# Turning t on VectorE and ScalarE instead of TensorE, in a kernel that multiplies by a 5120x5120 matrix and its transpose

## The edit

The even half of t stays in PSUM, ScalarE copies the odd half to `tT_sb`, VectorE adds the two into `tT_sb` and transposes it by 32x32 blocks in place. ScalarE then copies the blocks to all four quadrants of `t_rep` with eight copies of 32x512, and with four copies of 32x256 picks each quadrant's own part for `sum_rest` (`t_own`). In the last panel `t_rep` is another buffer, in memory of a set that is no longer needed. `turn_t` and `fold` are gone from TensorE and GpSimd, the ten copies from VectorE. What waited for `turn_t` now waits for the last quadrant matmuls (`main_done`).

```diff
-            def take_tT(p):
+            def take_odd(p):
                 act.wait_ge(t_summed, t_count(p, t_order(p)[-1]))
                 if p:
-                    act.wait_ge(t_turned, p)
-                nc.scalar.activation(tT_sb[:, :].rearrange("d (b q c) -> d b q c", b=SUB, c=Q),
-                                     tT_ps[p % 2][:, :].rearrange("d (q b c) -> d b q c", b=SUB, c=Q), ACT.Copy).then_inc(tT_ready, 1)
-
-            def take_quads(p):
+                    act.wait_ge(reps_ready, p)
+                nc.scalar.activation(tT_sb[:, :], tT_ps[p % 2][D:2 * D, :], ACT.Copy).then_inc(odd_taken, 1)
+
+            def repeat_t(p):
 
                 act.wait_ge(t_turned, p + 1)
-                if p:
-                    act.wait_ge(reps_ready, (NQ - 1) * p)
-                nc.scalar.activation(t_rep[:, 0, :], tq_ps[:, 0:SUB * D], ACT.Copy).then_inc(quads_ready, 1)
+                if p == LAST:
+                    act.wait_ge(main_done, MAIN_TILES * (LAST - 1))
+                    act.wait_ge(rest_summed, LAST)
+                elif p:
+                    act.wait_ge(main_done, MAIN_TILES * p)
+                for a in range(NQ):
+                    for dh in range(DH):
+                        last = nc.scalar.activation(reps(p)[a * Q:(a + 1) * Q, :, dh * Q:(dh + 1) * Q],
+                                                    tT_sb[dh * Q:(dh + 1) * Q, :].rearrange("c (k d) -> c k d", d=Q), ACT.Copy)
+                last.then_inc(reps_ready, 1)
+                act.wait_ge(reps_ready, p + 1)
+                for a in range(NQ):
+                    part = slice(a * Q, (a + 1) * Q)
+                    last = nc.scalar.activation(t_own[part, :, :], reps(p)[part, a * SUB:(a + 1) * SUB, :], ACT.Copy)
+                last.then_inc(own_ready, 1)
...
             for p in range(PANELS):
-                take_tT(p)
                 if p == 0:
-                    take_quads(0)
-                move(p)
-                if p:
-                    take_quads(p)
+                    move(0)
+                    take_odd(0)
+                    repeat_t(0)
+                elif p < LAST:
+                    take_odd(p)
+                    move(p)
+                    repeat_t(p)
+                else:
+                    take_odd(LAST)
+                    repeat_t(LAST)
+                    move(LAST)
...
-            def repeat_t(p):
-                dve.wait_ge(quads_ready, p + 1)
-                for a, to in ((0, 2), (2, 0)):
-                    last = nc.vector.tensor_copy(t_rep[to * Q:(to + 2) * Q, 2, :], t_rep[a * Q:(a + 2) * Q, 0, :])
-                last.then_inc(reps_ready, 1)
-                for s in SHIFTS[2:]:
-                    for a in range(NQ):
-                        q = shifted(a, s)
-                        last = nc.vector.tensor_copy(t_rep[a * Q:(a + 1) * Q, s, :], t_rep[q * Q:(q + 1) * Q, 0, :])
-                    last.then_inc(reps_ready, 1)
+            def turn_t(p):
+                dve.wait_ge(odd_taken, p + 1)
+                nc.vector.tensor_tensor(tT_sb[:, :], tT_ps[p % 2][0:D, :], tT_sb[:, :], ALU.add).then_inc(t_added, 1)
+                dve.wait_ge(t_added, p + 1)
+                nc.vector.transpose(tT_sb[:, :], tT_sb[:, :]).then_inc(t_turned, 1)
...
             for p in range(PANELS):
                 for g in range(2 * SET_GROUPS):
                     turn(p, g)
+                    if p == 0 and g == 2:
+                        turn_t(0)
                 if p:
-                    turn_rest(p)
-                    repeat_t(p)
-                else:
-                    repeat_t(p)
-                    turn_rest(p)
+                    turn_t(p)
+                turn_rest(p)
...
-            def turn_t(p):
-                pe.wait_ge(tT_ready, p + 1)
-                if p:
-                    pe.wait_ge(quads_ready, p)
-                for b in range(SUB):
-                    last = nc.tensor.matmul(tq_ps[:, b * D:(b + 1) * D], tT_sb[:, b * P:(b + 1) * P], fold[:, :],
-                                            start=True, stop=True)
-                last.then_inc(t_turned, 1)
...
             for p in range(LAST):
                 sum_rest(p)
                 sum_main(p)
-                turn_t(p + 1)
                 if p + 2 < PANELS:
                     for g in t_order(p + 2):
                         sum_t(p + 2, g)
```

More of the change, by code:

```diff
@@ L51, in gnn_layer_kernel @@
     SHIFTS = (0, 2, 1, 3)
+    MAIN_TILES = 2 * NQ
+    DH = D // Q
     ctx = ExitStack()
@@ L68, in gnn_layer_kernel @@
         e_sb = sb("e_sb", [P, ALL_BLOCKS, D])
-        tT_sb = sb("tT_sb", [P, W])
-        t_rep = sb("t_rep", [P, NQ, SUB * D])
+        tT_sb = sb("tT_sb", [D, W])
+        t_rep = sb("t_rep", [P, NQ * SUB, D])
+        t_own = sb("t_own", [P, SUB, D])
         ident = sb("ident", [P, P])
-        fold = sb("fold", [P, D])
         diag_sb = sb("diag_sb", [P, ALL_BLOCKS])
@@ L83, in gnn_layer_kernel @@
         tT_ps = [pb(f"tT_ps{k}", [P, BANK]) for k in range(2)]
-        tq_ps = pb("tq_ps", [P, BANK])
+        spare_ps = pb("spare_ps", [P, BANK])
         x_in = [sem(f"x_in{u}") for u in range(PAIRS)]
@@ L92, in gnn_layer_kernel @@
         ident_ready = sem("ident_ready")
-        fold_ready = sem("fold_ready")
         c_ready = sem("c_ready")
@@ L110, in gnn_layer_kernel @@
         t_summed = sem("t_summed")
-        tT_ready = sem("tT_ready")
+        odd_taken = sem("odd_taken")
+        t_added = sem("t_added")
         t_turned = sem("t_turned")
-        quads_ready = sem("quads_ready")
         reps_ready = sem("reps_ready")
+        own_ready = sem("own_ready")
+        main_done = sem("main_done")
         turned = sem("turned")
@@ L119, in gnn_layer_kernel @@
         rest_summed = sem("rest_summed")
-        main_summed = sem("main_summed")
         hT_act = sem("hT_act")
@@ L176, in gnn_layer_kernel, with reps @@
         hT_last = FREE[:, 8 * BANK:9 * BANK]
+        last_rep = FREE[:, 9 * BANK:11 * BANK].rearrange("c (k d) -> c k d", d=D)
+        def reps(p):
+            return last_rep if p == LAST else t_rep
         def ego_work(k):
@@ L204, in shifted @@
             return (a + s) % NQ
-        ring = (tT_ps[0], tT_ps[1], tq_ps, h_ps[0], h_ps[1], h_ps[2], h_ps[3], h_ps[4])
+        ring = (tT_ps[0], tT_ps[1], spare_ps, h_ps[0], h_ps[1], h_ps[2], h_ps[3], h_ps[4])
         def centred_ps(k):
@@ L240, in load_set @@
                 if n >= SETS:
-                    sp.wait_ge(t_turned, (n - SETS) // 2 + 2)
+                    sp.wait_ge(main_done, MAIN_TILES * ((n - SETS) // 2 + 1))
                 for k in range(SET_GROUPS):
@@ L277, in _ @@
                                base=0, pattern=[[-1, P]], channel_multiplier=1).then_inc(ident_ready, 1)
-            pool.wait_ge(ident_ready, 1)
-            pool.tensor_tensor(fold[:, :], ident[:, 0:D], ident[:, D:P], ALU.add).then_inc(fold_ready, 1)
             for u in range(PAIRS):
@@ L307, in _ @@
             pool.wait_ge(moved_pool, moved)
-            pool.wait_ge(t_turned, LAST)
+            pool.wait_ge(main_done, MAIN_TILES * (LAST - 1))
             pool.memset(c_blk, 0.0).then_inc(pstep, 1)
@@ L388, in _ @@
             for p in range(PANELS):
-                take_tT(p)
                 if p == 0:
-                    take_quads(0)
-                move(p)
-                if p:
-                    take_quads(p)
-            act.wait_ge(main_summed, 1)
+                    move(0)
[9 more added lines that the diff above has]
+                    move(LAST)
+            act.wait_ge(main_done, MAIN_TILES * PANELS)
             for a in range(2):
@@ L512, in _ @@
                     turn(p, g)
+                    if p == 0 and g == 2:
+                        turn_t(0)
                 if p:
-                    turn_rest(p)
-                    repeat_t(p)
-                else:
-                    repeat_t(p)
-                    turn_rest(p)
-            dve.wait_ge(main_summed, 1)
+                    turn_t(p)
+                turn_rest(p)
+            dve.wait_ge(main_done, MAIN_TILES * PANELS)
             for a in range(2, NQ):
@@ L565, in sum_t @@
                 if p >= 2 and g == 0:
-                    pe.wait_ge(tT_ready, p - 1)
+                    pe.wait_ge(t_added, p - 1)
                 pe.wait_ge(landed(p, g), landings(p, g))
@@ L573, in sum_t @@
                 last.then_inc(t_summed, 1)
-            def turn_t(p):
-                pe.wait_ge(tT_ready, p + 1)
-                if p:
-                    pe.wait_ge(quads_ready, p)
-                for b in range(SUB):
-                    last = nc.tensor.matmul(tq_ps[:, b * D:(b + 1) * D], tT_sb[:, b * P:(b + 1) * P], fold[:, :],
-                                            start=True, stop=True)
-                last.then_inc(t_turned, 1)
             def sum_rest(p):
-                pe.wait_ge(quads_ready, p + 1)
+                pe.wait_ge(own_ready, p + 1)
                 pe.wait_ge(rest_turned, p + 1)
@@ L590, in sum_rest @@
```

(13 more changed lines are left out.)

## What the kernel has to compute

```python
h = relu(layernorm(x))                              # x is 5120 x 64, float32
u = par_u[0]*par_u[1] * (diag_u[:,None]*h[:2048] @ W_u) + h[:2048]
i = par_i[0]*par_i[1] * (diag_i[:,None]*h[2048:] @ W_i) + h[2048:]
e = concatenate([u, i])
g = adj @ (adj.T @ e)                               # adj is 5120 x 5120, float32
out = x + layernorm(g) * gamma + beta + h
```

## Where the time went without the edit

| what | value |
|---|---|
| time, median of 3 (lowest to highest) | 410.58 us (409.61 to 410.73) |
| the profiled execution: time, span | 410.75 us, 408.9 us |
| TensorE busy | 382.4 us, 93% of the span |
| VectorE busy | 285.1 us, 70% |
| ScalarE busy | 111.7 us, 27% |
| GpSimd busy | 105.3 us, 26% |
| mean busy share of the 16 DMA engines, 150 to 185 us | 0.83 |
| granted clock of TensorE, 80 to 395 us | 1.00 |

### Its profile

How to read it: one execution, slowest core, us unless ns; L and a number is a source line. 1 busy time by engine, 2 the same in 40 slices (tenths; PEclk the granted TensorE clock), 3 DMA queues, 4 the chain that set the end, 5 groups by cost and what they waited for, 6 DMA issues and landing times.

```text
span 408.9 us, 8279 instructions
## 1 busy us (share of the span) xinstructions
PE 382.4 (93%) x3740; PEld 153.1 (37%) x3740; DVE 285.1 (70%) x261; ACT 111.7 (27%) x135; POOL 105.3 (26%) x108
## 2 busy tenths in 40 slices
PE   0698996999999999999999999999999999999993
PEld 0434331343343334334333433433343343334463
DVE  4874999999837936983793698379269737926035
ACT  2322170710260071026007102500710250071031
POOL 1121580610160061016006102600610250072005
PEclk9999998999999999999999999999999999999998
DMA  6999979769939966992995699299579929400003
GB/s 192 389 386 386 381 259 340 277 222 375 387 100 367 387 224 229 393 387 78 371 386 218 235 393 387 78 372 387 211 238 392 386 85 369 178 3 2 2 2 128
DMA packets 57842, 108.16 MB, mean 264 GB/s; under 512 B 4048, under 2 KB 6608, under 8 KB 57808
## 3 DMA queue, kind: packets, MB, share of 16 engines
q1 hardware_dynamic: 55920, 107.55, 73.0%
q10 hardware_dynamic: 1888, 0.09, 0.3%
HBM read 106.32 MB, written 1.31 MB: 263 GB/s over the span
## 4 chain that ended last, share of the span: by engine, by line
PE 80%; issue 8%; POOL 4%; DMA 3%; DVE 3%; ACT 1%; POOLq 0%; SPq 0%
PE tT_ps L570 41%; PE h_ps L611 27%; PE h_ps L590 8%; PE tq_ps L580 2%; DMA rest<-in_adj_dram 2%; POOL rest_kept L304 2%; PE h_ps L556 1%; POOL x_sb L326 1%; DVE sets L436 1%; DMA x_sb<-in_x_dram 1%; DVE stats L434 1%; ACT sets L352 1%; ACT sets L341 0%; DVE stats L440 0%; POOLq L54 0%
## 5 line engine op out<-in xcount | busy, mean ns | idle before, releaser
L471 DVE STREAM_TRANSPOSE sets<-sets 128x2048 f32<-128x2048 f32 x80 | 176.6, 2274 | 0.2
L570 PE MATMUL tT_ps<-sets,e_sb 128*64 128x512 f32 x640 | 143.8, 601 | 0.0
L304 POOL COPY rest_kept<-rest 32x1024 f32<-32x1024 f32 x80 | 82.9, 1036 | 235.0 <-PE h_ps L590 230.7
L611 PE MATMUL h_ps<-sets,t_rep 32*64 32x512 f32 x2560 | 139.9, 589 | 0.6 <-ACT t_rep L376 0.6
L478 DVE STREAM_TRANSPOSE rest_kept<-rest_kept 128x2048 f32<-128x2048 f32 x20 | 45.0, 2288 | 69.0 <-POOL rest_kept L304 69.0
L361 ACT ACTIVATE rest_kept<-rest 32x1024 f32<-32x1024 f32 x80 | 84.3, 1054 | 27.1 <-PE h_ps L590 26.3
L611 PEld LDWEIGHTS h_ps<-sets,t_rep 32*64 32x64 f32 x2560 | 57.0, 132 | 82.1 <-issue 81.1
L570 PEld LDWEIGHTS tT_ps<-sets,e_sb 128*64 128x64 f32 x640 | 45.3, 138 | 86.8 <-issue 85.0
L368 ACT ACTIVATE tT_sb<-tT_ps 128x512 f32<-128x512 f32 x10 | 6.0, 598 | 155.9 <-PE tT_ps L570 155.9
L570 PE MATMUL tT_ps<-rest,e_sb 128*64 128x512 f32 x160 | 37.7, 612 | 3.5 <-DMA rest<-in_adj_dram 3.3
L590 PE MATMUL h_ps<-rest_kept,t_rep 128*64 128x512 f32 x160 | 36.1, 593 | 0.0
(11 more groups left out here) (49 smaller groups left out, 91.4 us busy)
## 6 DMA issues: line engine op xcount, KB each, us to landing
sets<-in_adj_dram SPq DMA_DIRECT2D x80, 1024.0 KB, 13.7
rest<-in_adj_dram SPq DMA_DIRECT2D x20, 1024.0 KB, 7.5
x_sb<-in_x_dram SPq DMA_DIRECT2D x5, 256.0 KB, 3.9
out_dram<-x_sb SPq DMA_DIRECT2D x10, 128.0 KB, 1.8
sets<-in_L_gnn_W_u_dram SPq DMA_DIRECT2D x2, 16.0 KB, 5.0
sets<-in_L_gnn_W_i_dram SPq DMA_DIRECT2D x2, 16.0 KB, 4.4
gamma_sb<-in_L_gnn_ln_gamma_dram ACTq DMA_DIRECT2D x1, 32.0 KB, 5.3
beta_sb<-in_L_gnn_ln_beta_dram ACTq DMA_DIRECT2D x1, 32.0 KB, 5.9
```

What stands on the lines that cost most here:

```text
L304: pool.tensor_copy(dst, src).then_inc(moved_pool, 1)
L471: nc.vector.transpose(tile, tile).then_inc(turned, 1)
L570: last = nc.tensor.matmul(tT_ps[p % 2][half * D:(half + 1) * D, :], e_sb[:, g * RB + r, :], nat_rows(p, g)[:, r, :], start=(g == 0 and r < ...
L611: nc.tensor.matmul(h_ps[a][j * D:(j + 1) * D, :], t_rep[part, s, b * D:(b + 1) * D], set_rows(p, j)[part, :, column:column + Q], start=(p ...
```

## Measured

The edit saved 2.5% of the run time.

The changed kernel takes 400.66 us (median of 4, 399.40 to 402.30), the kernel before 410.65 us (median of 4). The ratio is 0.9753, with a 95% interval of 0.9728 to 0.9777: faster by 10.0 us, against 10.5 us forecast. The profiled execution of the changed kernel took 399.88 us, with a span of 398.1 us (before: 410.75 us, 408.9 us).

A forecast was written before the change was run, and what follows sets the result against it. TensorE was taken to bound the kernel between 70 and 390 us. From 410.6 us, 8.3 us (panels 1 to 8) and 2.2 us (before the last panel) were subtracted, giving 400.1 us, range 398.6 to 402.8.

The forecast's parts named there:

- TensorE's queue: Between 70 and 390 us TensorE bounds the kernel; taking the eight turning matmuls out of its queue saves 1.04 us per panel.
- the lighter VectorE: VectorE loses 3.0 us of copies per panel and gains about 1.5; no term of the forecast sum came from it.
- The 0.8 us change of tile shape stays: Ahead of the turning matmuls TensorE idles about 0.8 us; this remains, since the summing matmuls have the full-height shape too.
- The new chain hides: After a panel's quadrant stage, ScalarE's twelve copies take 6.2 us, against 17 us of summing matmuls running meanwhile.
- The last panel, 2.2 us: Before the last panel the quadrant stages touch; the second starts at 373.6 instead of 375.76, shape change and ScalarE wait included.
- The eight panels, 8.3 us: Panels 1 to 8 each lose the 1.04 us of turning matmuls before the first summing matmul, 8.3 us in all.
- the miss that I named: Milder miss: loads, already busy 0.83 of the time, come late for shorter panels and take back some of the gain.
- Panel 0 gives nothing: Panel 0's turning lies in a stretch ending with a 3.3 us wait for rest rows, so removing it gains nothing.
- The two oversized terms: The forecast gains of 8.3 us in panels 1 to 8 and 2.2 us before the last panel.

## Looking back

### Why the prediction was right

**The main cause: TensorE's queue.** I forecast 400.1 us, by taking the eight turning matmuls (those of `turn_t`), 1.04 us, out of each of eight panels, and 2.2 us out of the last. Measured: 400.66 us against 410.65. The kernel is faster because TensorE, whose queue is full, has these matmuls no longer in it: a panel that waits for no load takes 34.67 us where it took 35.70. With eight matmuls on constants put back where the turning ones stood, and everything else of the change kept, every panel took 35.70 us again and the kernel 408.4 us: 7.7 us of the 10.0 us gain came back (8.3 of 10.8 us by the profiled spans). With only one of the four turning products computed in the kernel before, and nothing else changed, it took 404.8 us against 411.5 us. Neither the lighter VectorE nor the earlier loads has a share of the panels' gain.

**The 0.8 us change of tile shape stays: right, but its size was misread.** I took it for idle time of TensorE, and it is that of the weight loads; it entered the sum of the panels on neither side. The weight loads' pause now stands ahead of the summing matmuls, 0.81 us as it was ahead of the turning ones. TensorE's row is full across it: a quadrant stage and what follows start 13.92 us apart with such a change behind the stage and 13.78 us apart in the last panel, where the next stage has the same shape. So a change costs the queue about 0.14 us, not 0.8. The Trainium skill ("TensorEngine Tiling (Array Packing)", Key Properties) says that changing the tiling mode drains TensorE; the trace agrees where the quadrant stages end, with 0.81 us against the 0.25 us between two groups of weight loads in a stage. It does not show it everywhere: in the kernel with the constant matmuls the quadrant weight loads of the last panel follow the full-size ones after 0.07 us (373.11 to 373.18).

**The new chain hides: right.** I estimated 6.2 us for ScalarE's twelve copies; they take 6.8 (629 and 415 ns each), and end 10.2 us before they are wanted. In the last panel the eight copies end at 357.68 us, 7.3 us before the second quadrant stage starts. VectorE's add and transpose take 1.34 us, against about 1.5. VectorE turns 32x32 blocks only, which is what the Trainium skill ("VectorE: DVE Perf Modes", The three transpose paths) states; the change lives with it because quadrant matmuls want t in 32-row pieces anyway, and ScalarE's copies set the pieces where they belong.

**The last panel, 2.2 us: right in kind, too large.** It gave 1.86 us. I put the start of the second quadrant stage 13.4 us behind the first, by taking one matmul's duration off the busy span; it starts 13.78 us behind (351.17 to 364.95). Of the 1.86, 0.64 was the wait for ScalarE, which stays away with the constant matmuls in place, 1.03 the matmuls themselves and about 0.2 the two changes of shape.

**The eight panels, 8.3 us: too large, by the miss that I named**, loads that come late for the shorter panels. Single panels took up to 35.03 us, since the last row group of a set landed late, and the eight gained 7.2 us. With one of ten row groups no longer loaded, each had exactly 34.67 us: 1.07 us came back in the panels, and the kernel took 398.7 us. So loads that were in time for a 35.7 us panel are just late for some of 34.7 us. With the set loads begun 1.6 us later relative to the rest rows the kernel took 404.9 us.

**"Panel 0 gives nothing": right for the turning matmuls, and yet the stretch was faster.** Eight constant matmuls put there as well left the time at 407.9 us, beside 408.4 us without them, so the waits for loads hide them. But the first stage on the rest rows starts 1.8 us earlier in the profile, and the two kernels with constant matmuls are 3.1 to 3.6 us faster than the one before, of which 0.64 is explained. I had put this stretch at nothing. The two oversized terms (1.4 us together) were offset by it, and that the time came within 0.6 us of the forecast is luck to that extent; by the panels alone it would have been about 401.6 us. ScalarE's order in panel 0 is not the reason (411.5 us with it alone in the kernel before, ratio 1.0013). In the two profiles 0.67 of the 1.8 us goes with a lower granted clock in 65 to 70 us (0.66 against 1.00), and 1.13 with rest rows that arrive later; whether the change brings either about remains open.

### What to carry to other kernels

When an engine's queue is full and nothing in it waits, price a removal by the starts of the neighbours (1.04 us here), not by the instruction's mean or its busy span, and check that whatever replaces it ends well ahead of its reader. Then ask which wait comes next: here a panel only 1 us shorter made the loads late in four of the eight panels, so a further cut in TensorE's work is likely to give less than its own time. And read a pause in the weight loads beside TensorE's own row: here 0.81 us of it cost 0.14. Constant matmuls put back in the same place tell whether a gain is time in the queue.

### What the runs showed of the hardware

- The turning block did not shrink with its count: 8 matmuls take 1.04 us, 2 take 0.37, more than a quarter.
- A change of tile shape behind a quadrant stage holds the weight loads back for 0.81 us and TensorE's matmuls for 0.14 us (13.92 against 13.78 us from the stage's start to the next).
- Half the elements did not halve ScalarE's copy within 32 partitions: 1024 elements per partition 1054 ns, 512 take 629 ns, 256 take 415 ns. Between these three that is a fixed part of about 200 ns (estimated from 2 x 629 - 1054 = 204 and 2 x 415 - 629 = 201).
- TensorE's granted clock fell in 65 to 70 us to 0.66 of the upper level (a mix of 2.4 and 1.2 GHz) behind a 4.2 us pause of the weight loads in the kernel before, and stayed at 1.00 behind one of 3.35 us in the changed one. A 4.13 us pause in the kernel with late set loads was followed by 0.50, a 4.36 us one in the kernel with ScalarE's order changed by 1.00, so the pause's length alone does not decide it in these traces.
